# Heads of two groups share a strip of output partitions in the first stage

## The chip, the cores and the metric

The kernel runs on one core of one Trainium2 chip. The metric is the device time of one execution in microseconds, as the median of a few runs.

## The reference, cut to what matters

The reference adds eight layers to a batch of 4 sequences of 512 tokens with 256 features. The change touches the first alone, a cross attention whose weights are a sigmoid and not a softmax:

```python
xn = _layernorm(x)                                  # 4 x 512 x 256
q = (xn @ Wq.T).reshape(B, L, 16, 16) * 16 ** -0.5  # 16 heads of 16 features
k = (ctx @ Wk.T).reshape(B, L, 16, 16)
v = (ctx @ Wv.T).reshape(B, L, 16, 16)
scores = sigmoid(einsum('blhd,bshd->bhls', q, k))
o = einsum('bhls,bshd->blhd', scores, v).reshape(B, L, 256)
x = x + o @ Wo.T
```

The seven layers that follow (a sparse attention block with its feed-forward, a causal attention, a quantised feed-forward, an autocorrelation layer, two mixtures of experts and a parallel attention) run after it, each in a stage of its own.

## The kernel before, in words

**Stages.** `build` calls eight stage functions one after the other. Each opens a `Stage`, which gives it its tiles and semaphores, and ends with a barrier of all engines (L44): no instruction of a stage starts before the stage ahead of it is done. Only the tokens `x_sb` stay in the chip's memory between stages.

**The work of the first stage.** `sigmoid_attention_stage` cuts the 16 heads into four groups (`HG`) of four, and the 512 keys into four tiles (`TT`) of 128. A pair is a group and a key tile of one sequence: 16 pairs a sequence (`PAIRS`), 64 in all (`ALL`). For one pair three things are done:
- `score` (L347): eight matmuls, for four heads side by side on row strips of the array, put the scores (128 keys by 512 queries for each head) into PSUM.
- ScalarE takes the sigmoid of four heads in two ACTIVATE instructions (L402) and writes `prob`.
- `weigh` (L367): for each of the four heads one matmul in 32-bit floats of `v` (128 keys by 32 columns, the 16 features of the head and 16 zeros) against `prob`. Head number `head` of the group writes partitions 32 x head to 32 x head + 31 of one PSUM bank (`AV_BANK`). The four key tiles of a group are accumulated there. A matmul in 32-bit floats shows as two records in the trace.

When the four tiles of a group are in, VectorE copies the bank to `oT[:, b, g, :]` (`rows`, L456). A strip of 32 partitions holds 16 features and 16 zeros, so a sequence has four such tiles, one for each group, and `wo` is laid out on the host in the same strips with its rows repeated.

**Side tasks.** The projections are cut into tasks of one PSUM bank: `k` (4 a sequence), `v` (2), `x` (2 turns of the normed tokens), `q` (4) and `out` (4, one for each tile of 128 tokens). An `out` task is `HG` = 4 matmuls in 32-bit floats (L334), accumulated over the groups. VectorE takes each task's result (`take`): the `k`, `x` and `q` results are split into two 16-bit parts, `v` is copied by one instruction into the first half of each head's 32 columns (L437), and `out` is added to the tokens (L450). GpSimd clears the second halves of `v` once, by one memset (L271).

**The order.** It is written out by hand. Sequence 0's `k`, `v`, `x` and `q` come first. Then a loop over the pairs issues on TensorE, in iteration n: `score(n + 1)`, the side task of that iteration if there is one, and `weigh(n - 1)`. Iterations 0 to 7 of a sequence carry `k`, `v` and `x` of the following one, 8 to 11 carry `out` of the sequence before, 12 to 15 `q` of the following one. So sequence 0 has no `out` tasks in the loop, sequences 1 to 3 carry twelve, and the last four stand behind the loop (`after`). In the last sequence the other iterations have no side task.

**Waits.** A side task waits until VectorE has taken the one before it from its bank (`side_free`). The first `weigh` of a group waits until the copy of the group before is made (`rows_out`), the first `out` task of a sequence for that of its last group. `score(n + 1)` waits for the first sigmoid of pair n. The function has a second form for pairs that are split into 16-bit parts (`split_pairs`); the kernel calls it with none, so nothing of that form is issued.

Of the kernel before, what the change touches and what calls it, by code (L numbers as in the profile page):

```python
# [155 lines left out]
    last.then_inc(inc, 1)  # L156


def sigmoid_attention_stage(core, split_pairs):

# [29 lines left out]
    after = [(kind, B - 1, i, (7, 5, 4, 3)[n]) for n, (kind, i) in enumerate(out_tasks)]  # L192
    tasks = before + [t for t in beside if t] + after
    number = {t[0:3]: n for n, t in enumerate(tasks)}
    split_no = {n: at for at, n in enumerate(n for n in range(ALL) if split_pairs(n))}

    with Stage(core, "l0x") as st:
        norm = Norm(st)
        raw = {n: st.sb(f"{n}_raw", [P, DC, cols]) for n, cols in (("wk", HG * P), ("wv", D), ("wq", HG * P))}
        wk, wv, wq = (st.sb(n, [P, 2, *raw[n].shape[1:]], F16) for n in ("wk", "wv", "wq"))  # L200
        wo = st.sb("wo", [P, HG, D])
        lo_rows = st.sb("lo_rows", [P, 1])
        xn = st.sb("xn", [P, TT, D])
        ctxT = st.sb("ctxT", [P, 2, DC, S])
# [1 line left out]
        c_parts = st.sb("c_parts", [P, 2, 2, DC, S], F16)  # L206
        k_hi, k_lo, q2 = (st.sb(n, [P, 2, HG, S], F16) for n in ("k_hi", "k_lo", "q2"))
        q_hi = st.sb("q_hi", [P, HG, S], F16)
        oT = st.sb("oT", [P, 2, HG, S])
        v = st.sb("v", [P, 2, TT, 4 * HG, 2, HALF])  # L210
        v_parts = st.sb("v_parts", [P, 2, TT, 4 * HG, 2, HALF], F16)
        prob = st.sb("prob", [P, KEPT, 4, S])
        p_hi, p_lo = (st.sb(n, [P, 2, 4, S], F16) for n in ("p_hi", "p_lo"))
        zeroed, ident_made = st.sem("ident_zeroed"), st.sem("ident_made")
        x_in = [st.sem(f"x_in{b}") for b in range(B)]
        raw_in = {n: st.sem(f"{n}_in") for n in raw}
# [4 lines left out]
        c0_hi, c0_ready, c_hi, c_ready = (st.sem(n) for n in ("context0_hi", "context0_ready", "context_hi", "context_ready"))  # L221
        v_zeroed = st.sem("v_zeroed")
        side_full, side_free = st.sem("side_full"), st.sem("side_free")
        scores_full, prob_ready, p_hi_ready, p_lo_ready = (
            st.sem(n) for n in ("scores_full", "prob_ready", "p_hi_ready", "p_lo_ready"))
        av_done, rows_out = st.sem("av_done"), st.sem("rows_out")
        block = st.block()

# [34 lines left out]
        @block.gpsimd  # L263
        def _(pool):
            G = nc.gpsimd
            G.memset(core.neg_half[:], -0.5)
            G.memset(core.ident[:], 0.0).then_inc(zeroed, 1)
            pool.wait_ge(zeroed, 1)
            G.affine_select(out=core.ident[:], in_=core.ident[:], compare_op=ALU.not_equal, fill=1.0,
                            base=0, pattern=[[-1, P]], channel_multiplier=1).then_inc(ident_made, 1)  # L270
            G.memset(v[:].rearrange("p i j h t d -> p (i j h) t d")[:, :, 1, :], 0.0).then_inc(v_zeroed, 1)  # L271

            def context(b):
                i = b % 2
                pool.wait_ge(ctx_in[i], 16 * (b // 2 + 1))
                if b >= 2:
                    pool.wait_ge(side_full, number["v", b - 2, 1] + 1)
                G.tensor_copy(c_parts[:, i, 0], ctxT[:, i]).then_inc(c_hi, 1)
                pool.wait_ge(c_hi, b)
                G.tensor_tensor(c_parts[:, i, 1], ctxT[:, i], c_parts[:, i, 0], ALU.subtract).then_inc(c_ready, 1)  # L280

            norm.pool(pool, 0)
            context(1)
            context(2)
            norm.pool(pool, 1)
            context(3)
            norm.pool(pool, 2)
            norm.pool(pool, 3)

        @block.tensor  # L290
        def _(pe):
# [9 lines left out]
            def side(task):  # L301
                kind, b, i, bank = task
                if bank in last_on:
                    pe.wait_ge(side_free, last_on[bank] + 1)
                last_on[bank] = number[task[0:3]]
                if kind in "kv" and i == 0:
                    if b:
                        pe.wait_ge(c_ready, b)
                    else:
                        pe.wait_ge(c0_ready, 1)  # L310
                        pe.wait_ge(weights_split, 1 if kind == "k" else 2)
                if kind == "k":
                    last = three(ps[:, bank, :], wk, tile(i), c_parts[:, b % 2], slice(0, S))
                elif kind == "v":
                    for n in range(2):
                        last = three(ps[:, bank, n * D:(n + 1) * D], c_parts[:, b % 2], tile(2 * i + n), wv, slice(0, D))
                elif kind == "x":
                    pe.wait_ge(xn_ready, b + 1)
                    if b == 0 and i == 0:
                        pe.wait_ge(ident_made, 1)  # L320
                    for j in range(TT):
                        last = nc.tensor.transpose(ps[:, bank, tile(j)], xn[:, j, tile(i)], core.ident[:])
                elif kind == "q":
                    if i == 0:
                        pe.wait_ge(side_free, number["x", b, DC - 1] + 1)
                        if b == 0:
                            pe.wait_ge(weights_split, 3)
                    last = three(ps[:, bank, :], wq, tile(i), x_parts, slice(0, S))
                else:
                    if i == 0:  # L330
                        pe.wait_ge(rows_out, (b + 1) * HG)
                        pe.wait_ge(wo_in, 16)
                    for g in range(HG):
                        last = nc.tensor.matmul(ps[:, bank, 0:D], oT[:, b % 2, g, tile(i)], wo[:, g, :],  # L334
                                                start=(g == 0), stop=(g == HG - 1))
                last.then_inc(side_full, 1)

            def score(n):
# [13 lines left out]
            def weigh(n):  # L352
                b, g, j = n // PAIRS, n // TT % HG, n % TT
                if n == 0:
                    pe.wait_ge(v_zeroed, 1)
                if j == 0 and n >= TT:
                    pe.wait_ge(rows_out, n // TT)
                if n in split_no:
                    pe.wait_ge(p_lo_ready, 2 * split_no[n] + 2)
                    parts = [(v_parts, probs[:, split_no[n] % 2]) for probs in (p_hi, p_lo)]  # L360
                else:
                    pe.wait_ge(prob_ready, 2 * n + 2)
                    parts = [(v, prob[:, n % KEPT])]
                for at, (values, probs) in enumerate(parts):
                    for head in range(4):
                        r = 32 * head
                        last = nc.tensor.matmul(ps[r:r + 32, AV_BANK, :], values[:, b % 2, j, 4 * g + head, :, :],  # L367
                                                probs[:, head, :], start=(j == 0 and at == 0),
                                                stop=(j == TT - 1 and at == len(parts) - 1), tile_position=(0, r))
                last.then_inc(av_done, 1)  # L370

            for task in before:
# [13 lines left out]
        def _(act):  # L386
# [9 lines left out]
            for n in range(ALL):  # L396
# [3 lines left out]
                for h in range(2):  # L400
                    bank = slot_bank(2 * n + h)
                    nc.scalar.activation(prob[:, n % KEPT, 2 * h:2 * h + 2, :], ps[:, bank:bank + 2, :], ACT.Sigmoid,  # L402
                                         scale=0.25).then_inc(prob_ready, 1)
                if n in split_no:
                    for h in range(2):
                        act.wait_ge(prob_ready, 2 * n + h + 1)
                        nc.scalar.activation(p_hi[:, split_no[n] % 2, 2 * h:2 * h + 2, :], prob[:, n % KEPT, 2 * h:2 * h + 2, :],
                                             ACT.Copy).then_inc(p_hi_ready, 1)

        @block.vector  # L410
        def _(dve):
# [15 lines left out]
            def take(task):  # L427
# [6 lines left out]
                elif kind == "v":  # L434
                    own = full.rearrange("p (j h d) -> p j h d", j=2, d=HALF)
                    js = slice(2 * i, 2 * i + 2)
                    last = V.tensor_copy(v[:, b % 2, js, :, 0, :], own)  # L437
                    if split_no:
                        hi_first(v_parts[:, b % 2, js, :, 0, :], own)
                        last = V.tensor_tensor(v_parts[:, b % 2, js, :, 1, :], own, v_parts[:, b % 2, js, :, 0, :], ALU.subtract)  # L440
                elif kind == "x":
                    hi_first(x_parts[:, 0, i, :], full)
                    last = V.tensor_tensor(x_parts[:, 1, i, :], full, x_parts[:, 0, i, :], ALU.subtract)
# [9 lines left out]
            def rows(n):  # L453
                b, g = n // PAIRS, n // TT % HG
                dve.wait_ge(av_done, n + 1)
                V.tensor_copy(oT[:, b % 2, g, :], ps[:, AV_BANK, :]).then_inc(rows_out, 1)  # L456

            def split(n):
                at = split_no[n]
                for h in range(2):  # L460
                    dve.wait_ge(p_hi_ready, 2 * at + h + 1)
                    V.tensor_tensor(p_lo[:, at % 2, 2 * h:2 * h + 2, :], prob[:, n % KEPT, 2 * h:2 * h + 2, :],
                                    p_hi[:, at % 2, 2 * h:2 * h + 2, :], ALU.subtract).then_inc(p_lo_ready, 1)

            dve.wait_ge(c0_hi, 1)
            V.tensor_tensor(c_parts[:, 0, 1], ctxT[:, 0], c_parts[:, 0, 0], ALU.subtract).then_inc(c0_ready, 1)
# [11 lines left out]
            for n in range(ALL + 1):  # L478
                b = n // PAIRS
                if n % PAIRS == 0 and b + 1 < B:  # L480
                    dve.wait_ge(x_in[b + 1], 16)
                    following = dict(zip((0, 2), tokens(b + 1)))
                if n >= 2 and (n - 2) % TT == TT - 1:
                    rows(n - 2)
                if n < ALL and beside[n]:
                    take(beside[n])
                if n % PAIRS in following:
                    following.pop(n % PAIRS)()
                if n in split_no:
                    split(n)  # L490
            rows(ALL - 1)
            for task in after:
                take(task)
# [3099 lines left out]
def build(nc, dram, out):  # L3593
    with ExitStack() as ctx:
        core = Core(nc, ctx, dram)
        sigmoid_attention_stage(core, lambda n: False)
        mixture_of_depths_stage(core)
        causal_attention_stage(core)
        quantised_ffn_stage(core)
# [6 lines left out]
def lay_out(inputs):  # L3606
# [8 lines left out]
    def expert_columns(gate, up, down):  # L3615
# [14 lines left out]
        "lo_rows": np.where(np.arange(P) % 32 < 16, 0.0, -1.0).astype(np.float32)[:, None],  # L3630
        "l0x_wq": strips(a["L0_xattn_Wq"].T),
        "l0x_wk": strips(a["L0_xattn_Wk"].T),
        "l0x_wv": a["L0_xattn_Wv"].T,
        "l0x_wo": strips(a["L0_xattn_Wo"]).T,
    }
    arrays |= {
        "pos": a["L0_ffn_position_ids"][:, 0:S].reshape(B, TT, P).transpose(2, 0, 1).reshape(P, B * TT),
# [88 lines left out]
```

## Time and profile before

| what | value |
|---|---|
| median of 3 runs | 1930.45 us (1927.8 to 1932.68) |
| profiled execution, span of its instructions | 1931.2 us |
| first stage, from the start to the last addition to the tokens | 223.7 us |
| of it the loop over pairs, with its last copy | 36 to 216 us |
| of it the last four `out` tasks | 216 to 223.7 us |

The page gives no time of the profiled execution other than its span. Engines are PE (TensorE matmul), PEld (TensorE weight load), DVE (VectorE), ACT (ScalarE), POOL (GpSimd) and SP. A row of windows gives the stretch and its length, then the busy time and (in brackets) the number of instructions of PE, PEld, DVE, ACT and POOL, the granted TensorE clock as a share of 2.4 GHz, the DMA engines' share and GB/s. A row of groups by line gives the busy time and the mean ns of one, and behind the second bar the idle time before them with its releasers. In a timeline row the first number is the start, the second the length of the piece, then engine, source line, operation, what is written and read, and the count of merged instructions; in brackets stands how long the engine had been idle before, and who released it.

### The profile page before, as it was taken

How to read it: one execution, taken by the hardware profiler on the slowest of the kernel's cores; microseconds unless marked ns; L12 is line 12 of the kernel's file. 1: busy time of each engine (PE TensorE's matmuls, PEld its weight loads, DVE VectorE, ACT ScalarE, POOL GpSimd, SP SyncE). 2: the span in 40 equal slices, each digit the busy share in tenths (PEclk: the TensorE clock that was granted, in tenths of full speed). 3: DMA queues.
4: the chain of work that ended last, by engine and by line, in shares of the span. 5: the costliest groups of instructions: out<-in, count | busy, mean ns of one | idle time of the engine just before them, and what ended most of it. 6: DMA issues, size and time to landing. Idle time of an engine off the chain costs nothing. (4 is left out here: it accounts for less than half of the span.)

```text
span 1931.2 us, 30471 instructions
## 1 busy us (share of the span) xinstructions
PE 1597.2 (83%) x10571; PEld 1046.1 (54%) x10574; DVE 1039.7 (54%) x2723; ACT 853.4 (44%) x1773; POOL 526.6 (27%) x566
## 2 busy tenths in 40 slices
PE   5999537783569958994899999999999963999994
PEld 2233237561246525773466655746756643888883
DVE  6543465557764164336685477378456546444443
ACT  2767303133512110232577377367557711555551
POOL 2000100001241016342337008206504505233321
PEclk8999866895889979997899999999999986999997
DMA  3000200201070112786114004203302213677775
GB/s 125 1 1 1 69 11 1 87 1 45 1 256 21 39 46 96 212 239 226 50 52 145 25 1 140 80 1 105 127 1 70 83 48 106 237 237 231 236 229 168
DMA packets 90976, 185.89 MB, mean 96 GB/s; under 512 B 10560, under 2 KB 56512, under 8 KB 90504
## 3 DMA queue, kind: packets, MB, share of 16 engines
q1 hardware_dynamic: 73320, 125.85, 20.1%
q0 software_dynamic: 17536, 58.51, 8.9%
q8 instruction: 67, 1.10, 0.2%
q14 instruction: 53, 0.43, 0.1%
HBM read 146.01 MB, written 44.40 MB: 99 GB/s over the span
## 5 line engine op out<-in xcount | busy, mean ns | idle before, releaser
L3466 ACT ACTIVATE l3x_prob<-l3x_biased,l3x_neg_max 128x512 f32<-128x512 f32 x256 | 183.8, 721 | 38.8 <-DVE l3x_neg_max L3562 35.4
L3562 DVE CUSTOM_DVE_ANT_0 l3x_biased<-ps,l3x_mask 128x512 f32<-128x512 f32 x256 | 173.6, 682 | 14.5 <-PE ps L3340 8.5
L2921 PE MATMUL ps<-l3f_x_hi,l3f_w 128*128 128x256 f16 x1012 | 171.3, 274 | 3.8 <-DVE l3f_x_lo L3048 2.4
L402 ACT ACTIVATE l0x_prob<-ps 128x1024 f32<-128x1024 f32 x128 | 122.6, 1027 | 79.5 <-PE ps L347 79.5
L3350 PE MATMUL ps<-ident,l3x_prob 128*128 128x128 f32 x1024 | 143.4, 284 | 1.4 <-ACT l3x_prob L3466 1.4
L2921 PE MATMUL ps<-l3f_x_lo,l3f_w 128*128 128x256 f16 x506 | 138.6, 274 | 0.0
L3475 ACT ACTIVATE l3x_probT<-ps 128x512 f32<-128x512 f32 x192 | 112.3, 587 | 44.1 <-PE ps L3350 43.8
L3366 PE MATMUL ps<-l3x_probT,l3x_v 128*64 128x256 f32 x1024 | 124.6, 385 | 5.0 <-ACT l3x_probT L3475 5.0
L3350 PEld LDWEIGHTS ps<-ident,l3x_prob 128*128 128x128 f32 x1024 | 112.6, 143 | 28.2 <-issue 22.4
L3037 DVE TENSOR_TENSOR l3f_h<-l3f_silu,ps 128x256 f32<-128x256 f32 x115 | 48.3, 421 | 140.6 <-ACT l3f_silu L2986 140.6
L2921 PEld LDWEIGHTS ps<-l3f_x_hi,l3f_w 128*128 128x128 f16 x1012 | 99.5, 98 | 18.6 <-issue 4.3
L2935 PE MATMUL ps<-l3f_w,l3f_h_hi 128*128 128x256 f16 x552 | 96.2, 274 | 0.0
L2879 POOL DMA_INDIRECT y_rows<-l3f_y,l3f_y_no x46 | 45.4, 988 | 181.3 <-ACT l3f_y L2995 174.3
L3366 PEld LDWEIGHTS ps<-l3x_probT,l3x_v 128*64 128x64 f32 x1024 | 67.8, 136 | 47.3 <-issue 12.0
L3573 DVE COPY l3x_probT<-ps 128x512 f32<-128x512 f32 x64 | 44.2, 691 | 89.6 <-PE ps L3350 88.8
L3337 PE MATMUL ps<-l3x_k_hi,l3x_q 128*128 128x512 f16 x256 | 78.2, 388 | 13.0 <-DVE l3x_neg_max L3562 12.8
L2986 ACT ACTIVATE l3f_silu<-ps 128x256 f32<-128x256 f32 x138 | 52.7, 382 | 81.8 <-PE ps L2921 80.2
L3263 PE MATMUL ps<-l3x_x_hi,l3x_w 128*128 128x512 f16 x256 | 81.9, 381 | 0.0
L3106 POOL TENSOR_TENSOR l3x_raw_parts<-l3x_raw,l3x_raw_parts 128x1088 f16<-128x1088 f32 x32 | 72.2, 2256 | 2.7
L367 PE MATMUL ps<-l0x_prob,l0x_v 128*32 128x512 f32 x512 | 68.0, 604 | 3.0 <-DVE l0x_oT L456 2.5
L3440 ACT ACTIVATE l3x_q<-ps 64x512 f16<-64x512 f32 x64 | 37.8, 591 | 60.4 <-PE ps L3263 60.0
L3234 POOL CAST l3x_o_hi<-l3x_o 128x256 f16<-128x256 f32 x64 | 28.1, 438 | 131.7 <-DVE l3x_o L3544 131.7
(619 smaller groups left out, 3609.1 us busy)
## 6 DMA issues: line engine op xcount, KB each, us to landing
l3f_w<-l3f_parts SPq DMA_DIRECT2D x23, 1408.0 KB, 6.7
l3f_w<-l3f_parts SPq DMA_DIRECT2D x23, 768.0 KB, 6.6
l3x_raw<-in_l3f_weights POOLq DMA_DIRECT2D x32, 544.0 KB, 4.0
l3f_parts<-l3x_raw_parts POOLq DMA_DIRECT2D x32, 544.0 KB, 3.2
l2f_w<-in_l2f_w SPq DMA_DIRECT2D x46, 256.0 KB, 3.2
xs_rows<-in_blank_rows SPq DMA_DIRECT2D x1, 5934.0 KB, 25.3
l2f_xs<-xs_rows SPq DMA_DIRECT2D x23, 258.0 KB, 3.4
l2f_y_in<-y_rows SPq DMA_DIRECT2D x8, 512.0 KB, 7.0
```

Of the source, the lines that this page charges most:

```text
L367: last = nc.tensor.matmul(ps[r:r + 32, AV_BANK, :], values[:, b % 2, j, 4 * g + head, :, :], probs[:, head, :], start=(j == 0 and at == 0) ...
L402: nc.scalar.activation(prob[:, n % KEPT, 2 * h:2 * h + 2, :], ps[:, bank:bank + 2, :], ACT.Sigmoid, scale=0.25).then_inc(prob_ready, 1)
L2921: last = nc.tensor.matmul(ps[:, f % RING, g * N:(g + 1) * N], w13[:, i, part, c * 2 * F + at:c * 2 * F + at + P], x[:, i, c, :], start=(n ...
L2935: last = nc.tensor.matmul(ps[:, 4 + i, j * D:(j + 1) * D], hT[0:m, i, f, j * P:(j + 1) * P], w2[0:m, i, part, f * D:(f + 1) * D], start=(n ...
L3106: G.tensor_tensor(lo, raw, hi, ALU.subtract).then_inc(self.lo_made, 1)
L3263: last = nc.tensor.matmul(out, a, b, start=(begin and n == 0), stop=(end and n == len(passes) - 1))
L3337: nc.tensor.matmul(ps[:, (u + i) % 3, :], q2[:, 2 * hp + i, tile], k_hi[:], start=True, stop=False)
L3350: last = nc.tensor.transpose(ps[:, turned_bank(unit), s * P:(s + 1) * P], prob[:, unit % 4, s * P:(s + 1) * P], core.ident[:])
L3366: last = nc.tensor.matmul(ps[rows, av_bank(group), 0:HALF].rearrange("p (j q) -> p j q", j=2), v[:, s, :], probT[:, group % 2, :, i, s * P ...
L3466: nc.scalar.activation(prob[:, unit % 4, :], biased[:, unit % 4, :], ACT.Exp, scale=-1.0, bias=neg_max[:, u // 4, u % 4:u % 4 + 1], accum_ ...
L3475: nc.scalar.activation(prob_slot(made), ps[:, turned_bank(made), :], ACT.Copy).then_inc(copied[0], 1)
L3562: V.tensor_tensor_reduce(out=biased[:, unit % 4, :], in0=ps[:, u % 3, :], in1=mask[:, u % 8 // 2, :], scale=-1.0, scalar=3.0e38, op0=ALU.a ...
```

## The change

The heads of groups 0 and 1 share `oT` tile 0, those of groups 2 and 3 tile 1: a head of an even group has its 16 features in the first half of its strip of 32 partitions and zeros in the second, a head of an odd group the other way round. The PSUM bank is accumulated over the eight pairs of two groups. `wv` and `wo` are laid out in that order on the host. The unused second form is taken out.

```diff
-        wo = st.sb("wo", [P, HG, D])
+        wo = st.sb("wo", [P, DC, D])
...
-        oT = st.sb("oT", [P, 2, HG, S])
+        oT = st.sb("oT", [P, 2, DC, S])
...
-            G.memset(v[:].rearrange("p i j h t d -> p (i j h) t d")[:, :, 1, :], 0.0).then_inc(v_zeroed, 1)
+            for t in range(2):
+                last = G.memset(v[:].rearrange("p i j (t h) u d -> p (i j) t h u d", t=2)[:, :, t, :, 1 - t, :], 0.0)
+            last.then_inc(v_zeroed, 1)
...
-                        pe.wait_ge(rows_out, (b + 1) * HG)
+                        pe.wait_ge(rows_out, (b + 1) * DC)
                         pe.wait_ge(wo_in, 16)
-                    for g in range(HG):
-                        last = nc.tensor.matmul(ps[:, bank, 0:D], oT[:, b % 2, g, tile(i)], wo[:, g, :],
-                                                start=(g == 0), stop=(g == HG - 1))
+                    for c in range(DC):
+                        last = nc.tensor.matmul(ps[:, bank, 0:D], oT[:, b % 2, c, tile(i)], wo[:, c, :],
+                                                start=(c == 0), stop=(c == DC - 1))
...
-                if j == 0 and n >= TT:
-                    pe.wait_ge(rows_out, n // TT)
...
+                if j == 0 and g % 2 == 0 and n:
+                    pe.wait_ge(rows_out, n // (2 * TT))
+                pe.wait_ge(prob_ready, 2 * n + 2)
+                for head in range(4):
+                    r = 32 * head
+                    last = nc.tensor.matmul(ps[r:r + 32, AV_BANK, :], v[:, b % 2, j, g % 2 * 8 + g // 2 * 4 + head, :, :],
+                                            prob[:, n % KEPT, head, :], start=(j == 0 and g % 2 == 0),
+                                            stop=(j == TT - 1 and g % 2 == 1), tile_position=(0, r))
...
-                    last = V.tensor_copy(v[:, b % 2, js, :, 0, :], own)
...
+                    for t in range(2):
+                        last = V.tensor_copy(v[:, b % 2, js, 8 * t:8 * t + 8, t, :], own[:, :, 8 * t:8 * t + 8, :])
...
-                V.tensor_copy(oT[:, b % 2, g, :], ps[:, AV_BANK, :]).then_inc(rows_out, 1)
+                V.tensor_copy(oT[:, b % 2, g // 2, :], ps[:, AV_BANK, :]).then_inc(rows_out, 1)
...
-                if n >= 2 and (n - 2) % TT == TT - 1:
+                if n >= 2 and (n - 2) % (2 * TT) == 2 * TT - 1:
                     rows(n - 2)
...
-        sigmoid_attention_stage(core, lambda n: False)
+        sigmoid_attention_stage(core)
...
-        "l0x_wv": a["L0_xattn_Wv"].T,
-        "l0x_wo": strips(a["L0_xattn_Wo"]).T,
+        "l0x_wv": a["L0_xattn_Wv"].T.reshape(D, 2, 2, 64).transpose(0, 2, 1, 3).reshape(D, D),
+        "l0x_wo": a["L0_xattn_Wo"].T.reshape(2, 2, 4, 16, D).transpose(0, 2, 1, 3, 4).reshape(D, D),
```

## Rows read from the trace of the kernel before

**Rows 1.** Windows: a sequence in the loop, and the tail
```profile
80.00:129.00 49.00, 47.54 (x368) 17.23 (x368) 22.33 (x45) 30.62 (x32) 1.01 (x1) 1.00 0.00 1
...
216.00:224.50 8.50, 7.14 (x32) 6.00 (x32) 1.68 (x4) 0.00 (x0) 0.00 (x0) 1.00 0.00 0
```

**Rows 2.** Groups by line in the first 330 us
```profile
L334 PE MATMUL ps<-l0x_wo,l0x_oT 128*128 128x256 f32 x128 | 31.1, 389 | 0.9 <-issue 0.9
...
L334 PEld LDWEIGHTS ps<-l0x_wo,l0x_oT 128*128 128x128 f32 x128 | 23.2, 189 | 9.5 <-issue 6.0 <-DVE l0x_x_parts L443 0.9
...
L450 DVE TENSOR_TENSOR x_sb<-x_sb,ps 128x256 f32<-128x256 f32 x16 | 6.7, 421 | 41.2 <-PE ps L334 41.2
...
L437 DVE COPY l0x_v<-ps 128x512 f32<-128x512 f32 x8 | 5.4, 689 | 8.5 <-PE ps L297 8.5
```

**Rows 3.** Timeline, sequence 1: iterations with `v`, `x` and `out` side tasks
```profile
95.63 1.07 PE L367 MATMUL ps<-l0x_prob,l0x_v 128*32 128x512 f32 x8
...
98.59 1.07 PE L367 MATMUL ps<-l0x_prob,l0x_v 128*32 128x512 f32 x8
...
100.72 1.06 PE L367 MATMUL ps<-l0x_prob,l0x_v 128*32 128x512 f32 x8
...
102.30 0.66 PE L322 MATMUL ps<-ident,l0x_xn 128*128 128x128 f32 x4
...
102.88 1.07 PE L367 MATMUL ps<-l0x_prob,l0x_v 128*32 128x512 f32 x8
...
104.46 1.99 PE L334 MATMUL ps<-l0x_wo,l0x_oT 128*128 128x256 f32 x8
...
106.39 1.06 PE L367 MATMUL ps<-l0x_prob,l0x_v 128*32 128x512 f32 x8
...
107.52 0.69 DVE L456 COPY l0x_oT<-ps 128x512 f32<-128x512 f32 x1 [0.60 <-PE ps L367]
...
109.85 1.06 PE L367 MATMUL ps<-l0x_prob,l0x_v 128*32 128x512 f32 x8
...
111.51 1.94 ACT L402 ACTIVATE l0x_prob<-ps 128x1024 f32<-128x1024 f32 x2 [1.52 <-PE ps L347]
...
113.31 1.07 PE L367 MATMUL ps<-l0x_prob,l0x_v 128*32 128x512 f32 x8
```

**Rows 4.** Timeline of the tail: first and last of its four additions
```profile
216.09 7.14 PE L334 MATMUL ps<-l0x_wo,l0x_oT 128*128 128x256 f32 x32 [0.86 <-issue]
218.10 0.42 DVE L450 TENSOR_TENSOR x_sb<-x_sb,ps 128x256 f32<-128x256 f32 x1 [2.10 <-PE ps L334]
...
223.28 0.42 DVE L450 TENSOR_TENSOR x_sb<-x_sb,ps 128x256 f32<-128x256 f32 x1 [1.30 <-PE ps L334]
224.58 0.34 SPq L578 DMA_DIRECT2D l0f_rw<-in_l0f_rw  x1
```

**Rows 5.** Timeline, last sequence: iterations without a side task
```profile
180.09 16.61 ACT L402 ACTIVATE l0x_prob<-ps 128x1024 f32<-128x1024 f32 x18 [1.10 <-PE ps L347]
...
189.08 0.16 PEld L367 LDWEIGHTS ps<-l0x_prob,l0x_v 128*32 128x32 f32 x8 [0.47 <-DVE l0x_oT L456]
```

**Rows 6.** Timeline of the head, before the loop
```profile
1.73 1.80 POOL L271 MEMSET l0x_v<- 128x2048 f32 x1
...
10.36 1.55 POOL L137 TENSOR_TENSOR l0x_rstd<-l0x_var,neg_half 128x4 f32<-128x4 f32 x1 [6.83 <-DVE l0x_var L124]
...
22.70 1.28 DVE L437 COPY l0x_v<-ps 128x512 f32<-128x512 f32 x2
23.89 0.68 DVE L420 CAST l0x_x_parts<-ps 128x512 f16<-128x512 f32 x1
...
26.73 6.67 PE L297 MATMUL ps<-l0x_x_parts,l0x_wq 128*128 128x512 f16 x24 [7.54 <-DVE l0x_x_parts L443]
```

**Rows 7.** Windows of the second stage
```profile
264.00:300.00 36.00, 26.40 (x138) 22.43 (x137) 15.22 (x60) 7.20 (x13) 3.13 (x3) 0.80 0.05 15
300.00:350.00 50.00, 38.99 (x204) 33.71 (x205) 28.48 (x64) 16.99 (x72) 0.69 (x1) 0.56 0.00 0
```

More of the change, by code:

```diff
@@ L156, in transpose_tokens, with sigmoid_attention_stage @@
     last.then_inc(inc, 1)
-def sigmoid_attention_stage(core, split_pairs):
+def sigmoid_attention_stage(core):
     nc, dram, ps = core.nc, core.dram, core.ps
@@ L194, in sigmoid_attention_stage @@
     number = {t[0:3]: n for n, t in enumerate(tasks)}
-    split_no = {n: at for at, n in enumerate(n for n in range(ALL) if split_pairs(n))}
     with Stage(core, "l0x") as st:
@@ L208, in sigmoid_attention_stage @@
         q_hi = st.sb("q_hi", [P, HG, S], F16)
-        oT = st.sb("oT", [P, 2, HG, S])
+        oT = st.sb("oT", [P, 2, DC, S])
         v = st.sb("v", [P, 2, TT, 4 * HG, 2, HALF])
-        v_parts = st.sb("v_parts", [P, 2, TT, 4 * HG, 2, HALF], F16)
         prob = st.sb("prob", [P, KEPT, 4, S])
-        p_hi, p_lo = (st.sb(n, [P, 2, 4, S], F16) for n in ("p_hi", "p_lo"))
         zeroed, ident_made = st.sem("ident_zeroed"), st.sem("ident_made")
@@ L223, in sigmoid_attention_stage @@
         side_full, side_free = st.sem("side_full"), st.sem("side_free")
-        scores_full, prob_ready, p_hi_ready, p_lo_ready = (
-            st.sem(n) for n in ("scores_full", "prob_ready", "p_hi_ready", "p_lo_ready"))
+        scores_full, prob_ready = st.sem("scores_full"), st.sem("prob_ready")
         av_done, rows_out = st.sem("av_done"), st.sem("rows_out")
@@ L355, in weigh @@
                     pe.wait_ge(v_zeroed, 1)
-                if j == 0 and n >= TT:
-                    pe.wait_ge(rows_out, n // TT)
[L358 to L369, printed above, removed]
+                if j == 0 and g % 2 == 0 and n:
[6 more added lines that the diff above has]
+                                            stop=(j == TT - 1 and g % 2 == 1), tile_position=(0, r))
                 last.then_inc(av_done, 1)
@@ L403, in _ @@
                                          scale=0.25).then_inc(prob_ready, 1)
[L404 to L408, printed above, removed]
         @block.vector
@@ L436, in take @@
                     js = slice(2 * i, 2 * i + 2)
-                    last = V.tensor_copy(v[:, b % 2, js, :, 0, :], own)
-                    if split_no:
-                        hi_first(v_parts[:, b % 2, js, :, 0, :], own)
-                        last = V.tensor_tensor(v_parts[:, b % 2, js, :, 1, :], own, v_parts[:, b % 2, js, :, 0, :], ALU.subtract)
+                    for t in range(2):
+                        last = V.tensor_copy(v[:, b % 2, js, 8 * t:8 * t + 8, t, :], own[:, :, 8 * t:8 * t + 8, :])
                 elif kind == "x":
@@ L455, in rows @@
                 dve.wait_ge(av_done, n + 1)
-                V.tensor_copy(oT[:, b % 2, g, :], ps[:, AV_BANK, :]).then_inc(rows_out, 1)
[L458 to L463, printed above, removed]
+                V.tensor_copy(oT[:, b % 2, g // 2, :], ps[:, AV_BANK, :]).then_inc(rows_out, 1)
             dve.wait_ge(c0_hi, 1)
@@ L488, in _ @@
                     following.pop(n % PAIRS)()
-                if n in split_no:
-                    split(n)
             rows(ALL - 1)
```

## The prediction

> **What bounds the kernel now.** I read the table of windows first, because the change lies in one stage, and the share of busy time over the whole kernel says nothing about it. In a full sequence of the loop TensorE is busy 47.54 of 49.00 us, VectorE 22.33 and ScalarE 30.62, at the full clock; in the tail TensorE is busy 7.14 of 8.50 [rows 1]. So TensorE's order of work sets the time there. The groups by line then show what the change can reach: the `out` matmuls, 128 records, 31.1 us busy [rows 2]. Next comes the timeline, because the question is whether an iteration gets shorter when this work does. Iterations are read from one `weigh` to the next: with `v` at its side 98.59 - 95.63 = 2.96 us, with `x` 102.88 - 100.72 = 2.16 us, with `out` (113.31 - 106.39) / 2 = 3.46 us [rows 3]. The period follows the length of the side task, and ScalarE sits idle 1.52 us in an `out` iteration waiting for scores [rows 3]. Only where there is no side task is ScalarE continuously busy: 18 sigmoids in 16.61 us, 0.92 each, 1.85 a pair [rows 5]. The stage ends with the last addition, at 223.28 + 0.42 = 223.70, and the next one starts its first DMA at 224.58, behind a barrier [rows 4]. All that is saved ahead of that point moves the rest of the kernel forward.
>
> **The change part by part.**
>
> *Half the `out` matmuls.* 16 tasks go from four matmuls (eight records) to two (four records). In the tail tasks follow each other, and the additions that take them are (223.28 - 218.10) / 3 = 1.727 us apart [rows 4]: 0.216 us a record. Four records fewer are 0.863 us a task. Check in the loop: an `out` iteration is 3.46 - 2.16 = 1.30 us longer than an `x` iteration, whose side task is four records of 128 columns in place of 256 [rows 3], 4 x 0.108 = 0.43; and 1.727 - 0.43 = 1.30. So a matmul's pace in the loop is that of the tail.
> Twelve tasks lie in the loop. The iteration goes to 3.46 - 0.863 = 2.60 us. ScalarE needs 1.85 and keeps some 0.66 us of its idle 1.52. An addition of 0.42 us [rows 2] must be done before the next side task, with 3.46 - 1.99 = 1.47 us of other matmuls between. The copy of 0.69 us at 107.52 ends at 108.21, and the `weigh` that waits for it starts at 109.85 [rows 3]: 1.64 us of slack, of which 0.78 is left. So all of it is saved: 12 x 0.863 = 10.4 us.
> Four tasks stand in the tail, where an addition of 0.42 stays shorter than a task of 0.863: 4 x 0.863 = 3.45 us. Together 13.8 us.
> Two other ways of pricing this term. Half of the group's busy time of 31.1 us would be 15.6. But the first `out` task holds the array from 104.46 to 106.39 [rows 3], 1.93 us, of which 1.727 is the pace of its records; the other 0.20 comes once a task, however short, and is not halved. The Trainium skill (TensorEngine Tiling (Array Packing), "Tiling Modes") says that a change of tiling mode drains the engine; every side task stands between two such changes, before and after. The trace agrees with 0.20 us a task, and by the rule 15.6 would be too much.
> The Trainium skill (Perfetto Trace Analysis, "Identifying the Most-Contended Engine") holds the busy share of weight loads to be the better measure of TensorE than that of matmuls. By it the term would be half of the group's 23.2 us, 11.6. The trace disagrees here: in the tail a load takes 0.189 us and the records come every 0.216, so columns set the pace and loads follow.
>
> *The same `weigh` matmuls.* They keep their number, their 32 columns and the zeros in half of these; only the place of the zeros and the length of the accumulation differ. Nothing, from both sides.
>
> *Half the copies of the bank.* 8 of 16 copies of 0.69 us fall away, those of the even groups, and with them the wait of the following group's first `weigh`. Where a removed wait shows, as the 0.47 us at 189.08, ScalarE is continuously busy and sets the pace [rows 5]; in the other sequences a side task stood before that `weigh` and hid the copy. I take 0; at most 8 x 0.47 = 3.8 us would be gained if each were on the path. No wait is added: the `out` tasks wait for the same last copy as before.
>
> *Two copies for `v` in place of one.* Each moves 256 elements a partition in place of 512. The nearest rows are 0.689 us for 512 and 0.421 for the addition of 256 [rows 2], 0.268 less. Before the loop VectorE works through the results one after the other, and the next TensorE task waits 7.54 us for it, so here it is on the path. Two copies of 512 take 23.89 - 22.70 = 1.19 us to the next instruction, 0.595 each [rows 6]; one of 256 is then 0.327, two are 0.654, and two tasks cost 2 x 0.06 = 0.12 us. Not less than 0, since the same elements are moved; at most 2 x (2 x 0.689 - 0.595) = 1.6, if the narrower pattern made each as long as the whole. I take 0.12, from the rows of the same source and count. The six `v` tasks in the loop are hidden by the 1.47 us between two side tasks. Without this cover they would cost up to 6 x 0.69 = 4.1 us.
>
> *Two memsets, and a smaller `wo`.* GpSimd's memset takes 1.80 us; GpSimd then idles 6.83 us until 10.36 [rows 6]. Even two of 1.80 fit in. `wo` has half the bytes, so SP's issue of it gets shorter, and the tokens of sequences 2 and 3 behind it in SP's queue come earlier; nobody waits for these. 0, no loss possible.
>
> The sum is 13.8 - 0.1 = 13.7 us. The profiled execution spans 1931.2 us, so 1917.5. The page gives no other time of it; the span lies 0.75 above the median of the runs and within them, so I take the same difference from the median: 1930.45 - 13.7 = **1916.7 us**.
>
> **The rivals.**
>
> *The iteration has another floor.* If what binds the `v` iteration at 2.96 us also held the `out` one, the loop would give 12 x 0.50 = 6.0 and the whole 6.0 + 3.45 - 0.1 = 9.3 us: 1921.1. For it: `v` hands over to VectorE by the same semaphores and bank as `out`. Against: the `x` iteration runs at 2.16 with the same hand-over.
>
> *Only the tail counts.* If ScalarE took over as the bound, 3.3 us would be left: 1927.1, no change that can be told. Its 1.85 us a pair against 2.60 speak against it; for it, only that it binds in the iterations without a side task.
>
> *More than the columns.* If the 0.20 us a task or the copies that fall away count after all, the gain is between 13.7 and 13.7 + 3.8 = 17.5: about 1914.
>
> *Slower.* The second stage's matmuls start from a cold clock after a long idle time, and the granted clock there is 0.80 of 2.4 GHz from 264 to 300 us and 0.56 from 300 to 350 [rows 7]. The change moves their start by 14 us against whatever the clock gate follows. If the lower level, 1.2 GHz, held through both, 26.40 x (0.80 / 0.50 - 1) = 15.8 and 38.99 x (0.56 / 0.50 - 1) = 4.7 us would be lost at most, 20.5, and the time be 1937.3. It decides against the change from 13.7 us of loss on. For it: a half clock in the second stretch although TensorE is 78% busy. Against: the order of work in that stage is the same, it starts from a barrier, and the three runs, which need not meet the clock alike, differ by 4.9 us in all.
>
> **How the numbers follow.** The forecast has a chance of 0.77, more than the columns 0.09, another floor 0.07, only the tail 0.03, and the slower case 0.04, half of which stops at no change. A measurement of this kernel can tell 0.3%, 5.8 us, from no change. So faster has 0.77 + 0.09 + 0.07 = 0.93, the same 0.05, slower 0.02. The range reaches from 1912 (13.7 us and the copies' 3.8, with 1 us of scatter) to 1921.5 (the other floor, which also holds the dear copies of `v` in the head, 1918.2, with the runs' own 2.5 us of scatter).
>
> **What would show it.** Of the trace after: 64 records in the `out` group at the same 0.216 us pace; `out` iterations of 2.60 us with some 0.66 us of ScalarE idle before each pair; additions in the tail 0.86 us apart; 8 copies of the bank; 16 `v` copies near 0.42 us; and the first matmul for `q` near 26.85. The first DMA of the second stage should come 13.7 us earlier, near 210.9, and every later stage be as long as before. I am wrong if `out` iterations stay near 2.96 or above, if the `v` copies hold up a side task, or if the first stage ends earlier as said and a later one gives it back.

## The result, and the profile after

| | before | changed |
|---|---|---|
| median, 4 runs each | 1930.38 us (1927.8 to 1932.68) | 1916.95 us (1915.37 to 1917.54) |
| ratio, with its 95% interval | | 0.9931 (0.9917 to 0.9945) |
| span of the profiled execution | 1931.2 us | 1913.5 us |
| first stage: first `weigh` to the last addition | 43.20 to 223.70: 180.50 us | 44.14 to 210.80: 166.66 us |
| first DMA of the second stage | 224.58 | 211.69 |
| from there to the end | 1706.6 us | 1701.8 us |

13.4 us faster; 13.7 were forecast, 1916.7 against 1916.95. The two spans differ by 17.7, because the profiled execution of before took, by an estimate made below, some 2.6 us more than its kernel's median, and that of the changed kernel was its shortest run; the last row of the table shows where the difference lies. The first `weigh`, before and after:

```profile
43.20 1.06 PE L367 MATMUL ps<-l0x_prob,l0x_v 128*32 128x512 f32 x8
```

```profile
44.14 1.07 PE L359 MATMUL ps<-l0x_prob,l0x_v 128*32 128x512 f32 x8
```

The groups by line of the changed kernel, first 215 us, in the columns of [rows 2]:

```profile
L332 PE MATMUL ps<-l0x_wo,l0x_oT 128*128 128x256 f32 x64 | 17.3, 400 | 0.9 <-issue 0.9
...
L425 DVE COPY l0x_v<-ps 128x256 f32<-128x256 f32 x16 | 5.9, 418 | 11.3 <-PE ps L295 11.3
...
L441 DVE COPY l0x_oT<-ps 128x512 f32<-128x512 f32 x8 | 5.5, 691 | 12.0 <-PE ps L359 12.0
```

Half the records, eight copies of the bank, sixteen `v` copies of 0.418 us. The busy time of the `out` group fell from 31.1 to 17.3, 13.8 us and not by half: each visit has a part that doesn't shrink.

Its timeline in sequence 1, the `out` iterations ([rows 3]):

```profile
105.39 1.13 PE L332 MATMUL ps<-l0x_wo,l0x_oT 128*128 128x256 f32 x4
...
106.45 1.07 PE L359 MATMUL ps<-l0x_prob,l0x_v 128*32 128x512 f32 x8
...
109.05 1.07 PE L359 MATMUL ps<-l0x_prob,l0x_v 128*32 128x512 f32 x8
...
110.71 1.94 ACT L394 ACTIVATE l0x_prob<-ps 128x1024 f32<-128x1024 f32 x2 [0.66 <-PE ps L345]
...
111.65 1.07 PE L359 MATMUL ps<-l0x_prob,l0x_v 128*32 128x512 f32 x8
```

From one `weigh` to the next (111.65 - 106.45) / 2 = 2.60 us, where it was 3.46; ScalarE's idle time went from 1.52 to 0.66.

Its tail, and the head ([rows 4, 6]):

```profile
207.79 0.42 DVE L435 TENSOR_TENSOR x_sb<-x_sb,ps 128x256 f32<-128x256 f32 x1 [1.24 <-PE ps L332]
...
210.38 0.42 DVE L435 TENSOR_TENSOR x_sb<-x_sb,ps 128x256 f32<-128x256 f32 x1 [0.44 <-PE ps L332]
211.69 0.34 SPq L554 DMA_DIRECT2D l0f_rw<-in_l0f_rw  x1
```

```profile
22.58 1.41 DVE L425 COPY l0x_v<-ps 128x256 f32<-128x256 f32 x4
23.91 0.68 DVE L407 CAST l0x_x_parts<-ps 128x512 f16<-128x512 f32 x1
...
26.73 8.11 PE L295 MATMUL ps<-l0x_x_parts,l0x_wq 128*128 128x512 f16 x24 [7.82 <-DVE l0x_x_parts L428]
```

The additions are (210.38 - 207.79) / 3 = 0.863 us apart. In the head the `q` matmuls take 8.11 us where they took 6.67, and the loop starts 0.94 later. Little of this belongs to the change: the same kernel, run again below, took 7.00 us, and the kernel with two of four below, whose head is that of before, took 7.58 us and started its loop at 43.98.

### The profile page after: what moved, and what is told of

Same layout as the page of the kernel before. It is cut to its first block and busy times, and to the rows that moved or that the text cites. A ratio compares the mean times of both kernels' runs of the same rounds, so it can differ in the third digit from the quotient of the medians.

```text
span 1913.5 us, 30339 instructions
## 1 busy us (share of the span) xinstructions
PE 1582.3 (83%) x10510; PEld 1032.4 (54%) x10510; DVE 1034.2 (54%) x2723; ACT 853.1 (45%) x1773; POOL 526.5 (28%) x567
```

## The experiments

The changed kernel is called "after". Each of the following ran beside the kernel before, on the same chip as it; ratios are to it.

**The kernel before, once more.** No edit.

> The kernel before, once more, to see how far its own profile differs between executions. In the first pair of profiles the later stages, whose code is untouched, took 1706.6 us before and 1701.8 after. Theory (scatter of the granted clock, not the change): the span behind the first stage differs from 1706.6 by some us, anywhere from 1701 to 1707; the loop from the first weigh to the last addition is 180.5 us again, within 0.2. Rival (the change itself makes later stages shorter): 1706.6 again, within 1 us.

One execution, 1932.63 us. Windows by stage; the columns are those of [rows 1]. The sixth stage in the first profile of before, in this one, and in that of after:

```profile
679.99:899.38 219.39, 176.35 (x710) 126.81 (x710) 101.60 (x337) 48.03 (x95) 86.98 (x105) 0.88 0.50 154
```

```profile
681.17:898.57 217.40, 173.94 (x710) 125.46 (x710) 101.47 (x337) 47.95 (x95) 88.19 (x105) 0.89 0.50 156
```

```profile
667.40:882.11 214.71, 172.30 (x710) 124.60 (x710) 101.52 (x337) 48.03 (x95) 86.53 (x105) 0.91 0.51 157
```

The same 710 matmuls at a granted clock of 0.88, 0.89 and 0.91 take 219.4, 217.4 and 214.7 us. The span behind the first stage was 1930.8 - 224.53 = 1706.3 us, within 1 us of the first profile's, as the rival says, and inside the theory's range too: this run alone didn't decide between them. Of the 4.8 us between the first two profiles the sixth stage holds 4.68, and here, with the code of before, it took 2.0 us less than the first time. The loop with its tail was 223.64 - 43.19 = 180.45 us, as said.

**Four matmuls a task again.**

```diff
-        wo = st.sb("wo", [P, DC, D])
+        wo, no_wo = st.sb("wo", [P, DC, D]), st.sb("no_wo", [P, DC, D])
...
+            G.memset(no_wo[:], 0.0)
...
-                    for c in range(DC):
-                        last = nc.tensor.matmul(ps[:, bank, 0:D], oT[:, b % 2, c, tile(i)], wo[:, c, :],
-                                                start=(c == 0), stop=(c == DC - 1))
+                    for c in range(2 * DC):
+                        last = nc.tensor.matmul(ps[:, bank, 0:D], oT[:, b % 2, c % DC, tile(i)], (wo, no_wo)[c // DC][:, c % DC, :],
+                                                start=(c == 0), stop=(c == 2 * DC - 1))
```

> The changed kernel with four out matmuls a task again: two more, against a tile of zeros, so the result is the same. The eight copies of the bank, their waits and the two v copies stay as changed. Theory (the matmuls alone carry the gain): out iterations of 3.46 us, additions in the tail 1.73 apart, 13.8 us slower than the changed kernel, near 1930.8. Rival (fewer copies and waits carry part of the gain, up to 3.8 us): some 1927.

1930.75 us, ratio 0.9994 (0.9984 to 1.0004): the whole gain is gone. The first `weigh`, the tail's last addition and the next stage:

```profile
43.97 1.06 PE L360 MATMUL ps<-l0x_prob,l0x_v 128*32 128x512 f32 x8
...
224.00 0.42 DVE L436 TENSOR_TENSOR x_sb<-x_sb,ps 128x256 f32<-128x256 f32 x1 [1.31 <-PE ps L333]
225.31 0.34 SPq L555 DMA_DIRECT2D l0f_rw<-in_l0f_rw  x1
```

Loop and tail take 224.42 - 43.97 = 180.45 us, those of before within 0.05, with eight copies of the bank in place of sixteen.

**The kernel before with two of four.** The other half of the square: all copies, waits and the single `v` copy of before.

```diff
-                    for g in range(HG):
+                    for g in range(HG // 2):
...
-                                                start=(g == 0), stop=(g == HG - 1))
+                                                start=(g == 0), stop=(g == HG // 2 - 1))
```

> The kernel before with two of four out matmuls; it leaves out the projection of the heads of groups 2 and 3. All 16 copies of the bank, their waits and the single v copy stay as before. Theory: 13.8 us faster than before, near 1916.6, the same as the changed kernel within 0.3%. Rival (copies and waits carry part): up to 3.8 us slower than the changed kernel, near 1920.5.

1917.03 us, ratio 0.9927 (0.9913 to 0.9940). The same three rows:

```profile
43.98 1.06 PE L367 MATMUL ps<-l0x_prob,l0x_v 128*32 128x512 f32 x8
...
210.21 0.42 DVE L450 TENSOR_TENSOR x_sb<-x_sb,ps 128x256 f32<-128x256 f32 x1 [0.44 <-PE ps L334]
211.51 0.34 SPq L578 DMA_DIRECT2D l0f_rw<-in_l0f_rw  x1
```

Loop and tail take 210.63 - 43.98 = 166.65 us, against 166.66 of after. So the eight copies and their waits are worth nothing on the path, and the rival is refuted by both runs. In this stage the number of `out` matmuls is the whole effect.

**One matmul a task.**

```diff
-                    for c in range(DC):
+                    for c in range(1):
...
-                                                start=(c == 0), stop=(c == DC - 1))
+                                                start=(c == 0), stop=(c == 0))
```

> The changed kernel with one out matmul a task; it leaves out the projection of the heads of groups 2 and 3. Theory (records at 0.216 us each, 0.20 us a task that stays): out iterations of 2.60 - 0.43 = 2.17 us, an out task holding the array 0.63 us, tail additions near 0.43 us apart or held by VectorE at 0.35 to 0.42, 16 x 0.432 = 6.9 us faster than the changed kernel, near 1910.0. Rival (a floor of ScalarE or of the hand-over stands above 2.17): out iterations at 2.4 or more and less than 4 us gained, 1913 or more.

The stage did what the theory says, the kernel's time half of it: 1913.56 us (1913.09 to 1914.56), ratio 0.9911 (0.9898 to 0.9925), 3.4 below after and not 6.9. The timeline:

```profile
105.46 0.70 PE L332 MATMUL ps<-l0x_wo,l0x_oT 128*128 128x256 f32 x2
...
106.09 1.07 PE L359 MATMUL ps<-l0x_prob,l0x_v 128*32 128x512 f32 x8
...
108.26 1.06 PE L359 MATMUL ps<-l0x_prob,l0x_v 128*32 128x512 f32 x8
...
109.92 1.94 ACT L394 ACTIVATE l0x_prob<-ps 128x1024 f32<-128x1024 f32 x2 [0.23 <-PE ps L345]
...
202.25 1.72 DVE L435 TENSOR_TENSOR x_sb<-x_sb,ps 128x256 f32<-128x256 f32 x4 [0.81 <-PE ps L332]
204.85 0.34 SPq L554 DMA_DIRECT2D l0f_rw<-in_l0f_rw  x1
```

The iteration is 108.26 - 106.09 = 2.17 us, loop and tail take 202.25 + 1.72 - 44.21 = 159.76 us, 6.90 less than in after, and the second stage starts 211.69 - 204.85 = 6.84 us earlier. The rival (a floor above 2.17) is refuted; ScalarE, with 0.23 us idle, would be the bound soon. But the stages behind took 1912.8 - 204.85 = 1707.95 us where after's took 1701.8. Two of them, the second and third, in this run and in after:

```profile
204.85:350.39 145.54, 83.60 (x416) 70.42 (x416) 86.39 (x260) 24.96 (x86) 9.75 (x11) 0.66 0.09 27
350.39:416.99 66.60, 51.17 (x216) 36.83 (x216) 35.67 (x132) 20.40 (x53) 4.54 (x6) 0.87 0.19 64
```

```profile
211.69:356.09 144.40, 82.45 (x416) 69.61 (x416) 86.40 (x260) 24.95 (x86) 9.75 (x11) 0.67 0.09 27
356.09:421.54 65.45, 50.30 (x216) 36.34 (x216) 35.66 (x132) 20.40 (x53) 4.54 (x6) 0.87 0.19 65
```

The same instructions, VectorE and ScalarE as busy to 0.02 us, TensorE 1.15 and 0.87 us longer. It isn't the data: the kernel with two of four leaves out the same heads, and its stages behind took 1915.4 - 211.51 = 1703.9. An earlier start alone doesn't do it either: the last two kernels below start the second stage at 205.23 and 204.72, and their stages behind took 1909.3 - 205.23 = 1704.1 and 1908.4 - 204.72 = 1703.7. What lengthened these stages here isn't settled.

**After, once more.** No edit; base of the next three.

> The changed kernel once more, as the base of the two edits run beside it and as a second look at its later stages. Theory (the later stages scatter with the clock): time 1917 within 2 us; the first DMA of the second stage at 211 to 212; the span behind it not 1701.8 again but up to 4 us more. Rival (the change shortens the later stages): 1701.8 within 1 us.

1916.16 us (1913.92 to 1916.83), ratio 0.9916 (0.9903 to 0.9929). The head again:

```profile
26.58 7.00 PE L295 MATMUL ps<-l0x_x_parts,l0x_wq 128*128 128x512 f16 x24 [7.21 <-DVE l0x_x_parts L428]
...
43.53 1.06 PE L359 MATMUL ps<-l0x_prob,l0x_v 128*32 128x512 f32 x8
```

The same matmuls that took 8.11 us take 7.00, and the loop starts 0.61 earlier. The span behind the first stage is 1914.3 - 211.11 = 1703.2. Over seven profiles (two of before, two of after, the three with other counts) it lies between 1701.8 and 1708.0. By these profiles alone a part of it could belong to the change: the three that start the second stage near 225 took 1706.3 to 1706.9, those that start it near 211 took 1701.8 to 1703.9. Whole times speak against it. The kernels with four and with two of four matmuls start that stage 225.31 - 211.51 = 13.80 us apart, and their medians, on one chip, differ by 13.72; their sixth stages take 216.06 and 216.23 us. Here, on the other hand, the median of after is 16.7 us below that of the before beside it (1932.85), where the stage gives 13.8; a share of a few us is not excluded. The kernel before alone, in the 15 runs beside the first four experiments, went from 1928.57 to 1935.07.

**`x` earlier in the head.** A wait that the head's rows showed: TensorE stands still 7 to 8 us until VectorE has taken `k`, `v` and `x`.

```diff
-    before = [(kind, 0, i, n % 8) for n, (kind, i) in enumerate(k_tasks + v_tasks + x_tasks + q_tasks)]
+    before = [(kind, 0, i, n % 8)
+              for n, (kind, i) in enumerate(k_tasks[:2] + x_tasks + k_tasks[2:] + v_tasks + q_tasks)]
```

> The changed kernel with the x tasks of sequence 0 ahead of the last two k tasks. In the changed kernel TensorE idles 7.82 us before the first q matmul, comes back at half the clock, and q is taken by VectorE until 36.45. Theory: VectorE works without a gap from 17.3 us, 15 us of takes, so the last q is taken near 32.5 and all that follows comes 3 to 4 us earlier: near 1913.5. Rival (the clock falls in the new gap, in front of the x tasks, and q is as slow as before): less than 1 us.

1914.88 us (1910.95 to 1919.42), ratio 0.9914 (0.9898 to 0.9930): not told apart from after by its time. In the profile the first scores come at 30.09 in place of 35.32, but from 32 to 40 us the granted clock is 0.50, the lower of the two levels:

```profile
30.09 0.40 PE L346 MATMUL ps<-l0x_q,l0x_k_hi 32*128 32x512 f16 x4 [4.12 <-DVE l0x_q L432]
...
37.15 2.74 PE L296 MATMUL ps<-l0x_c_parts,l0x_wk 128*128 128x512 f16 x6 [0.61 <-DVE l0x_k_lo L421]
39.81 1.52 PE L360 MATMUL ps<-l0x_prob,l0x_v 128*32 128x512 f32 x8
```

Six `k` matmuls take 2.74 us, where they take 1.47 at the full clock, so of 5.2 us at the scores 3.7 are left at the first `weigh` (39.81 against 43.53). The gap moved from before `q` to behind it, [4.12 <-DVE l0x_q]. The stage ends 3.8 us earlier in this profile, as the theory said, and the median moved by 1.3.

**The statistics later.**

```diff
-                    following = dict(zip((0, 2), tokens(b + 1)))
+                    following = dict(zip((2, 3, 4), tokens(b + 1)))
```

Here `tokens` gives three parts: the statistics, their moments, the normalising.

> The changed kernel with the statistics of the next sequence's norm moved from iteration 0 to iterations 2 and 3 and the normalising from 2 to 4, so that the last copy of the bank isn't queued behind them. Theory: two waits of TensorE of 1.25 us each at the first weigh of sequences 1 and 2 go, and at most 0.5 us a sequence comes back in iteration 2: 1 to 2.5 us faster than the changed kernel, near 1915. Rival (VectorE is late one iteration further on, and TensorE waits there): no gain, 1917.

1913.51 us (1912.48 to 1917.23), ratio 0.9913 (0.9899 to 0.9927). The first `weigh` of sequence 1 in after (second run), and here:

```profile
86.24 0.69 DVE L441 COPY l0x_oT<-ps 128x512 f32<-128x512 f32 x1
...
86.98 1.07 PE L359 MATMUL ps<-l0x_prob,l0x_v 128*32 128x512 f32 x8 [1.25 <-DVE l0x_oT L441]
```

```profile
83.52 0.68 DVE L457 COPY l0x_oT<-ps 128x512 f32<-128x512 f32 x1
...
85.06 1.06 PE L372 MATMUL ps<-l0x_prob,l0x_v 128*32 128x512 f32 x8
```

The wait of 1.25 us is gone, and no other takes its place. First `weigh` to the next stage: 207.93 - 43.41 = 164.52 us, against 211.11 - 43.53 = 167.58. So 3.06, more than the 2.5 of the two waits: sequence 0's first iterations had a wait of 0.44 behind the same statistics. By the time alone the kernel isn't told apart from after: the intervals overlap.

**Both.**

> Both edits. If they touch different waits, their gains add: 4 to 6 us below the changed kernel, near 1912. If either is only moved along, the time is that of the other alone.

1911.11 us (1907.32 to 1912.16), ratio 0.9886 (0.9869 to 0.9902), 5.0 below after beside it; its interval ends where after's begins. The stage's end came 211.11 - 206.66 = 4.45 us earlier, not the 3.79 + 3.18 of the two: the part of the statistics is there (206.66 - 41.66 = 165.00 from the first `weigh`), that of `x` only in part, with the first `weigh` 1.87 earlier and not 3.72. One thing differed in the head: VectorE normalised four tiles in 3.98 us beside GpSimd's split of a context, where with `x` earlier alone the context had landed half a microsecond later and they took 1.38. That was a suspect for both, the slow normalising and the gain that fell short; the last two kernels test it.

**Both, with GpSimd waiting for the normalising.**

```diff
+            pool.wait_ge(xn_ready, 1)
             context(1)
```

> The kernel with the x tiles asked for earlier and the projection's statistics later, and one wait more: GpSimd begins to split the first context tiles only when VectorE has normalised the first group of x tiles. Theory (VectorE and GpSimd slow each other when both work on SBUF at the same time): VectorE's four normalisations of the first group take about 1.4 us together in every profile, where they took about 4.0 us with GpSimd's split beside them and 1.38 us where it came later; GpSimd's own pair takes 3.2 us instead of 4.2; the first stage starts up to 2.4 us earlier, and the time is about 1909, some 2 us under the same kernel without the wait. Rival (the late split and the quick normalising only coincided, and something else made VectorE slow): the normalisations take about 4 us also with GpSimd idle, and the time is the base's within 1 us or, since context comes later, above it.

**Both, once more.** No edit; base of the run above.

> The kernel with both edits once more, without the added wait, as the base of the run beside it: about 1911 us. Theory: in its profile the four normalisations take 4 us if GpSimd's split runs beside them and 1.4 us if the context tiles happen to land after them. Rival: their length does not follow GpSimd's split.

With the wait 1911.2 us (1908.25 to 1914.65), ratio 0.9891 (0.9874 to 0.9908); without it 1911.62 us (1910.24 to 1916.25), ratio 0.9900 (0.9884 to 0.9917): the same. The head, with the wait and then without:

```profile
11.79 1.38 DVE L143 TENSOR_SCALAR l0x_xn<-x_sb,l0x_mv,l0x_rstd 128x256 f32<-128x256 f32 x4 [0.94 <-POOL l0x_rstd L150]
...
13.24 1.04 POOL L290 CAST l0x_c_parts<-l0x_ctxT 128x1024 f16<-128x1024 f32 x1 [1.49 <-DVE l0x_xn L143]
13.27 2.09 DVE L419 TENSOR_TENSOR l0x_wq<-l0x_wq_raw,l0x_wq 128x1024 f16<-128x1024 f32 x1
...
14.37 2.98 POOL L292 TENSOR_TENSOR l0x_c_parts<-l0x_ctxT,l0x_c_parts 128x1024 f16<-128x1024 f32 x1
...
37.36 2.74 PE L310 MATMUL ps<-l0x_c_parts,l0x_wk 128*128 128x512 f16 x6 [0.60 <-DVE l0x_k_lo L438]
40.03 1.79 PE L374 MATMUL ps<-l0x_prob,l0x_v 128*32 128x512 f32 x8
```

```profile
11.84 1.03 POOL L290 CAST l0x_c_parts<-l0x_ctxT 128x1024 f16<-128x1024 f32 x1
11.89 3.97 DVE L143 TENSOR_SCALAR l0x_xn<-x_sb,l0x_mv,l0x_rstd 128x256 f32<-128x256 f32 x4 [0.94 <-POOL l0x_rstd L150]
12.95 2.12 POOL L292 TENSOR_TENSOR l0x_c_parts<-l0x_ctxT,l0x_c_parts 128x1024 f16<-128x1024 f32 x1
...
15.96 1.23 DVE L418 TENSOR_TENSOR l0x_wq<-l0x_wq_raw,l0x_wq 128x1024 f16<-128x1024 f32 x1
...
38.81 1.47 PE L309 MATMUL ps<-l0x_c_parts,l0x_wk 128*128 128x512 f16 x6 [0.77 <-DVE l0x_k_lo L437]
40.21 1.06 PE L373 MATMUL ps<-l0x_prob,l0x_v 128*32 128x512 f32 x8
```

The mechanism holds: the normalising is 1.38 us with GpSimd idle and 3.97 with its split beside it. Over the twelve profiles the four take 3.97 to 4.10 us where the split runs beside them, and 1.38 in the two where it comes later (0.36 us before their end in the one, behind it in the other). The first two of the four, without the wait:

```profile
11.89 1.12 DVE L143 TENSOR_SCALAR l0x_xn<-x_sb,l0x_mv,l0x_rstd 128x256 f32<-128x256 f32 x1 [0.94 <-POOL l0x_rstd L150]
...
12.94 2.28 DVE L143 TENSOR_SCALAR l0x_xn<-x_sb,l0x_mv,l0x_rstd 128x256 f32<-128x256 f32 x1
```

The first ends at 13.01, 0.14 behind GpSimd's cast (11.84 + 1.03 = 12.87), the second at 15.22, 0.15 behind its subtraction (12.95 + 2.12 = 15.07), and the last two take 0.72 together. It reads as VectorE waiting for each of GpSimd's instructions to end, and not as two engines at half speed.

It isn't a chain that decides the time, though. The first scores start at 30.33 with the wait and at 32.16 without, 1.83 us earlier; then the granted clock is low for longer, 0.50 from 32 to 40 us where without the wait it is 0.56 to 0.58 from 34 to 38 (six `k` matmuls in 2.74 and not 1.47, the `weigh` in 1.79 and not 1.06), and of the 1.83 us there are 0.18 left at the first `weigh`. The next stage starts at 205.23 and at 204.72. So my theory was right on the two engines and wrong on the 2 us. It was wrong, too, on GpSimd's pair, which takes longer with the wait (4.11 us to 3.23), since another instruction of VectorE now runs beside it.

The second run of this kernel also takes back the suspicion about the shortfall. With the slow normalising the first `weigh` came at 40.21 and the next stage at 204.72, 6.39 us before after's 211.11 and near the 6.97 of the two edits. Between the two profiles of this kernel the granted clock from 12 to 45 us differs, 0.79 in the first and 0.90 in the second. The gain of both edits over after is 5.0 us by the medians of the first run; the second, beside other runs of before, has a ratio whose interval overlaps after's.

## Why the prediction was right

**The `out` matmuls, 13.8 us.** Predicted 16 x 0.863; measured 180.50 - 166.66 = 13.84. The pace stayed 0.216 us a record, the iterations came to 2.60, the additions to 0.863 apart, ScalarE's idle time to 0.66: each as written down. It came out this closely because every one of the 16 tasks was on the path, and because the price was read from differences of periods and not from the busy time, by which it would have been 15.6, or 11.6 by that of the weight loads. This holds for the stage, which took 166.66 and 166.68 us in the two profiles of after. That the kernel's median came within 0.25 us of the forecast is luck: in the second run it was 16.7 us below before, and single runs of one kernel differ by more than that distance.

**The part of a task that doesn't shrink.** From the start of an `out` task to the `weigh` behind it there are 1.93 us with eight records [rows 3], 1.06 with four (105.39 to 106.45), 0.63 with two (105.46 to 106.09). A line through them has 0.216 us a record and 0.20 left at none. The Trainium skill (TensorEngine Tiling (Array Packing), "Tiling Modes") names a drain at each change of tiling mode; the three runs agree that something of 0.20 us a task stays, but no run tells the drain from another cost of the change.

**Copies and waits, 0.** Right: with sixteen copies and two matmuls the loop and its tail take 166.65 us, with eight copies and four matmuls 180.45.

**`v` in two copies, 0.12 us in the head.** From the first copy to the next instruction there are 23.91 - 22.58 = 1.33 us where there were 1.19 [rows 6]: 0.14. In the loop they hide: the `v` iteration takes 2.96 us, as before.

**Memsets and `wo`, 0.** The memsets took 1.8 us together as before, and SP's issue of `wo` 0.70 us in place of 1.05. What wasn't seen is that the head starts about 0.1 us earlier, so that the first `q` matmul came at 26.73 as before and not at 26.85.

**What the sum left out.** The start of the second stage was to be at 210.9 and was at 211.69: in the profiled execution the `q` matmuls met a lower clock. And I let the profiled execution stand for the median. Each execution of after whose span is listed took 1.76 to 1.87 us more than its span (1915.37 against 1913.5, for one), and the second run of before 1.83 more, so by my estimate a span of 1931.2 of before belongs to a time near 1933, not 0.75 above the median but some 2.6. The forecast didn't suffer, because only the difference was carried over. Every later stage was to be as long as before: the sixth was 4.68 us shorter, the others were within 0.83.

**The rivals.** The other floor and the tail alone fall with the 2.60 us of the iteration, and more than the columns with the 13.84 of the stage. The slower case named the second stage. Before, it took

```profile
224.58:368.89 144.31, 82.34 (x416) 69.59 (x416) 86.45 (x260) 24.96 (x86) 9.76 (x11) 0.67 0.09 27
```

and after 144.40 us, at a granted clock of 0.67 both times. The granted clock does differ elsewhere, but between the shortest and the longest span of the later stages there are 6 us in these profiles, and not 20; the slower case needed 13.7.

## What to carry to other kernels

Price a shorter side task by the difference between the periods of iterations with long and with short ones, and check that the engine that waits has more idle time than is taken away; busy time divided by two counts what stays. Where one engine is the bound, the instructions taken off it pay at their full pace, as the `out` matmuls did here, while copies and waits that go with them may be worth nothing; test the two apart by undoing each alone. Below some 5 us in 1930, compare the edited stage in the traces, and not whole times, because the stages behind it scatter by more.

## What the runs showed of the hardware

The granted clock of identical matmuls differs from execution to execution: 24 `q` matmuls took 8.11 and 7.00 us in two profiles of one kernel, at the lower level of the granted clock until 32 us in the first (0.50) and until 30 in the second (0.50 and 0.51). The Trainium skill (TensorE: Matmul & The Clock Gate, "Part 1: The HAM clock gate (the "warmup" mystery)") says that the gate's rhythm doesn't start with the kernel, so that the point of change varies between runs. The traces agree that it varies; whether for that reason, no run here shows.

VectorE and GpSimd hold each other up, and not alike. Beside GpSimd's cast and subtraction, VectorE's four normalisations went from 1.38 to 3.97 us, while GpSimd's pair stayed at 3.2, as at 20.17 us in the run with the wait, beside other instructions of VectorE (1.04 and 2.13). With the wait VectorE's subtraction of `wq` started 0.03 us behind GpSimd's cast and took 2.09 us in place of 1.23, and GpSimd's subtraction, which started 0.99 us before VectorE's ended, took 2.98 in place of 2.12. That is what taking turns would give: from the end of the cast (14.28) VectorE needed 1.08 us, and from VectorE's end (15.36) GpSimd 1.99. With `x` earlier the same pairs give 1.09 and 1.98. The two profiles agree with turns; no run tests it further. The Trainium skill (GPSIMD Engine Reference, "1. Specifications") says that GpSimd shares its SBUF interfaces with VectorE, and that they collide where VectorE's instruction runs in a two-port mode or has two inputs in SBUF. The subtraction with two inputs agrees. The normalising has one tensor as its input and two scalars a partition; whether the two-port mode is at work there no run shows.

Twice a head that started its work earlier was at the lower clock for longer: with `x` early, 5.2 us at the first scores were 3.7 at the first `weigh`; with GpSimd's wait, 1.83 were 0.18. That the earlier start is the cause isn't shown: the two profiles of both edits have their first scores at 31.95 and 32.16, and their first `weigh` at 41.66 and 40.21, a difference of the same size with no edit at all. Why the clock fell there isn't settled.
